# Filler products of TensorE at the start of a four-block network: one group of seven in place of three groups

### What is the reference?

```python
x = x + 0.5 * ffn(layernorm(x), W)            # W reduced to its signs
x = x + ssm(layernorm(x), A, B, C, D)         # complex diagonal recurrence over 512 steps
x = x + 0.5 * ffn(layernorm(x), W)
x = x + 0.5 * moe(layernorm(x), ...)          # 8 experts, top 2, hidden 176, relu squared, and a shared expert
x = x + attention(layernorm(x), Wq, Wk, Wv, Wo)   # linear attention, 16 heads
x = x + 0.5 * moe(layernorm(x), ...)
...
def layernorm(x, eps=1e-05):
    m = jnp.mean(x, axis=-1, keepdims=True)
    v = jnp.var(x, axis=-1, keepdims=True)
    return (x - m) / jnp.sqrt(v + eps)
```

### What was edited?

`WARM` becomes one group of seven at an assumed 1.4 us. A filler is assumed to take 0.43 us in place of 0.22 us where TensorE's assumed free time is before 6.6 us, and a group of fewer than two products is not issued. In TensorE's queue the thirteen products ahead of the first transposes become seven. `filled` and `release` in the code of a group put a semaphore increment on its last two products.

```diff
--- before.py
+++ after.py
@@ -305,8 +305,10 @@
     "table_first": (VECTOR, 4.9, [1.6]), "table": (VECTOR, 4.9, RUN_US), "up_weights": (SCALAR, 10.7, [1.45]),
     "shared_weights": (SCALAR, 11.7, [0.45]), "down_weights": (SCALAR, 13.5, [1.45])}
 
-WARM = [(1.3, 6)]
+WARM = [(1.4, 7)]
 PRODUCT_US = 0.22
+FIRST_PRODUCT_US = 0.43
+FIRST = 6.6
 SETUP_RANK = dict.fromkeys(("table_base", "table_bound", "table_root", "table_first", "table"), 150.0)
 X_LOADED = [4.4, 5.6, 6.6, 8.2]
 
@@ -342,7 +344,7 @@
             rank[me] = SETUP_RANK.get(name, 1e3) + BOOST.get(name, 0.0) + FINE.get((name, min(i, 6)), LEVEL)[0]
     for i, (start, products) in enumerate(WARM):
         me = (None, "warm", (i, products))
-        todo[me], before[me], begin[me], rank[me] = ({TENSOR: Cost(products * PRODUCT_US)}, [("warm", i)], [("warm", i)]), [], start, -1e3
+        todo[me], before[me], begin[me], rank[me] = ({TENSOR: Cost(products * FIRST_PRODUCT_US)}, [("warm", i)], [("warm", i)]), [], start, -1e3
     before[None, "signs", 0].append((None, "sign_means", 0))
     for name, earlier in (("table_bound", "table_base"), ("table_root", "table_bound"), ("table_first", "table_root"), ("table", "table_first")):
         before[None, name, 0].append((None, earlier, 0))
@@ -397,12 +399,14 @@
 
             kept = sorted(range(BANKS), key=lambda j: bank_free[j])[:len(fills)]
             spare = [j for j in range(BANKS) if bank_free[j] <= engine_free[TENSOR] and j not in kept]
-            if spare:
-                j, products = spare[-1], int((at - engine_free[TENSOR]) * FILL / PRODUCT_US)
+            product = FIRST_PRODUCT_US if engine_free[TENSOR] < FIRST else PRODUCT_US
+            products = int((at - engine_free[TENSOR]) * FILL / product)
+            if spare and products > 1:
+                j = spare[-1]
                 order[TENSOR].append((None, "warm", (warmed, products)))
                 bank_of[None, ("warm", warmed)] = (j, turns[j])
                 turns[j] += 1
-                bank_free[j] = engine_free[TENSOR] + products * PRODUCT_US + 2.5 * HOP[TENSOR]
+                bank_free[j] = engine_free[TENSOR] + products * product + 2.5 * HOP[TENSOR]
                 warmed += 1
         engine_free[engine] = at + engines[engine].busy
         end[me] = at + engines[engine].done
```

### What does the profiler show before the change?

The page is one execution under the profiler, slowest core; times in us unless marked ns, Lnnn a source line. Parts: engine busy times, 40 slices in busy tenths (PEclk is TensorE's granted clock), DMA queues, the critical chain, the costliest instruction groups (busy, mean ns, idle before and its releaser), DMA issues.

```text
span 175.2 us, 4316 instructions
## 1 busy us (share of the span) xinstructions
PE 162.6 (93%) x1454; PEld 123.0 (70%) x1454; DVE 141.9 (81%) x534; ACT 115.5 (66%) x220; POOL 92.5 (53%) x165
## 2 busy tenths in 40 slices
PE   6996789788999979999999999999999999999992
PEld 2592436575577857877588889678877886878891
DVE  0599999999899999974799993599848996868770
ACT  3766140165695559899979696667796588489181
POOL 2063186977622635780770298637944764852600
PEclk9999889999999999999999999999999999999998
DMA  5970000000000000000000000000000010110011
GB/s 147 343 313 7 0 0 4 0 0 0 6 2 0 2 4 0 6 0 0 4 0 0 4 0 4 2 0 4 0 2 4 0 32 4 60 34 0 11 55 60
DMA packets 5317, 4.86 MB, mean 28 GB/s; under 512 B 432, under 2 KB 4784, under 8 KB 5296
## 3 DMA queue, kind: packets, MB, share of 16 engines
q1 hardware_dynamic: 5152, 4.37, 7.6%
q10 hardware_dynamic: 144, 0.22, 0.3%
HBM read 3.54 MB, written 1.05 MB: 26 GB/s over the span
## 4 chain that ended last, share of the span: by engine, by line
PE 66%; DVE 19%; POOL 7%; issue 5%; ACT 2%; DVEq 0%; POOLq 0%
PE bank L765 9%; PE bank L738 9%; PE bank L718 9%; PE bank L703 4%; PE bank L784 4%; PE bank L750 4%; PE bank L637 4%; DVE stats L1151 3%; PE bank L684 3%; PE bank L756 3%; PE bank L646 3%; PE bank L807 2%; DVE x L1172 2%; PE bank L707 2%; PE bank L822 2%
## 5 line engine op out<-in xcount | busy, mean ns | idle before, releaser
L1270 DVE SCALAR_TENSOR_TENSOR work<-bank,picked 128x512 bf16<-128x512 f32 (+1 forms) x72 | 42.2, 621 | 3.3 <-PE bank L718 3.0
L930 ACT ACTIVATE work<-bank 128x1024 bf16<-128x1024 bf16 x32 | 32.5, 1030 | 11.2 <-PE bank L738 11.2
L1031 POOL TENSOR_TENSOR work<-grown,picked 128x512 bf16<-128x512 f32 x24 | 24.5, 1040 | 19.3 <-ACT grown L923 10.7
L738 PE MATMUL bank<-ident_b,work 128*128 128x128 bf16 x352 | 26.4, 219 | 1.0 <-DVE work L1270 1.0
L1003 POOL TENSOR_SCALAR rstd<-moments 128x4 f32<-128x4 f32 x24 | 7.0, 292 | 37.3 <-DVE moments L1156 36.9
L738 PEld LDWEIGHTS bank<-ident_b,work 128*128 128x128 bf16 x352 | 21.6, 98 | 6.6 <-DVE work L1270 2.4
L718 PE MATMUL bank<-up_w,xl 128*128 128x512 bf16 (+1 forms) x96 | 26.1, 362 | 0.0
L1151 DVE BATCH_NORM_STATS2 stats<-x 128x6 f32<-128x128 f32 x96 | 21.9, 279 | 4.7 <-DMA x<-in_u 4.6
L892 ACT ACTIVATE xn<-x,rstd 128x128 f32<-128x128 f32 x34 | 14.4, 488 | 16.0 <-POOL rstd L1012 16.0
L765 PE MATMUL bank<-down_w,work 128*128 128x128 bf16 x352 | 24.2, 219 | 0.5 <-ACT work L930 0.5
L765 PEld LDWEIGHTS bank<-down_w,work 128*128 128x128 bf16 x352 | 21.6, 98 | 3.3 <-ACT work L930 0.7
(11 more groups left out here) (125 smaller groups left out, 321.4 us busy)
## 6 DMA issues: line engine op xcount, KB each, us to landing
x<-in_u SPq DMA_DIRECT2D x4, 256.0 KB, 4.9
out<-x SPq DMA_DIRECT2D x8, 128.0 KB, 1.8
pack_up<-in_up SPq DMA_DIRECT2D x1, 704.0 KB, 7.8
pack_down<-in_down SPq DMA_DIRECT2D x1, 704.0 KB, 9.1
pack_ssm<-in_ssm SPq DMA_DIRECT2D x1, 320.0 KB, 6.2
pack_attention<-in_attention SPq DMA_DIRECT2D x1, 256.0 KB, 9.2
pack_moe<-in_moe SPq DMA_DIRECT2D x1, 229.0 KB, 7.8
pack_first<-in_first ACTq DMA_DIRECT2D x1, 216.0 KB, 3.5
```

The lines of the kernel that those rows point to most:

```text
L738: last = nc.tensor.transpose(y[:, P * k:P * (k + 1)], hid[b][:, t, P * u:P * (u + 1)], ident_b[:])
L930: ins = nc.scalar.activation(hidT[b][:, g, 0:E, :], y.rearrange("p (u c) -> p u c", u=E), ACT.Square)
L1031: nc.gpsimd.tensor_tensor(h, g, weights, ALU.mult).then_inc(done["weigh_grown"][POOL][b], 1)
L1270: release(nc.vector.scalar_tensor_tensor(out=h, in0=u, scalar=0.0, in1=weights, op0=ALU.max, op1=ALU.mult), b, "up", n, t, j)
```

### How long did it take before?

| | |
|---|---|
| time, 3 runs | median 178.68 us (176.96 to 178.68) |
| the profiled execution's own time | 177.01 us |
| its span | 175.2 us, 4316 instructions |
| TensorE products busy | 162.6 us (93%) |
| VectorE busy | 141.9 us (81%) |
| ScalarE busy | 115.5 us (66%) |
| GpSimd busy | 92.5 us (53%) |
| chain that ended last, by engine | PE 66%, DVE 19%, POOL 7%, issue 5%, ACT 2% |

### Faster or slower?

| | before | after |
|---|---|---|
| median of 20 executions each | 176.91 us (175.78 to 178.72) | 175.44 us (174.96 to 176.79) |
| the profiled execution's own time | 177.01 us | 175.17 us |
| its span | 175.2 us, 4316 instructions | 173.4 us, 4304 instructions |
| TensorE products busy | 162.6 us (93%) | 159.2 us (92%) |
| VectorE busy | 141.9 us (81%) | 141.9 us (82%) |

The account below looks back on a forecast made before the run. The prediction took in-order TensorE, with its fillers, to hold the first block's path and VectorE to bind from there; of 2.1 us won, 1.7 was carried: 178.68 - 1.7 = 177.0 us, 8 times in 10 between 174.8 and 180.0.

Parts of the forecast that it names:

- Seven fillers end at 4.45 us, and the transposes start at about 4.6: TensorE's queue at the first block: 1.44 + 7 x 0.43 = 4.45 us, so the first transposes start 2.1 us earlier.
- From there VectorE binds, and what it begins earlier moves what follows: After the first transposes: VectorE busy 4.53 of 4.60 us, later 15.30 of 16.00, its queue in fixed order.
- the forecast's own row: Profile row of the kernel before that the prediction cited for VectorE as binding engine: busy 4.53 of 4.60 us.
- Some of the lead turns into waits for blocks of x: First block's path: last block of x lands only at 9.89 us, so of 2.1 us about 1.7 is carried.
- the 0.4 us taken off for x: Part of the 2.1 us earlier start not counted as carried (1.7 us), for VectorE's waits for blocks of x.
- A filler costs 0.43 us: Fillers ahead of the first transposes: 2.13/5 = 0.43 us each, against 0.23 us at 13 us.
- The base: Whole kernel: time before the change taken as 178.68 us, from which 1.7 us was subtracted.
- The plan may be reordered, by 1 to 2 us either way: Plan ordering every engine: 0.01 us in an early start can swap later steps, perhaps 1 to 2 us either way.
- The rival: with fewer fillers the doubled durations last until about 13 us: First real TensorE products stay slow, about 181.2 us; no chance of its own, slower by over 1% had 0.18.
- The forecast's price of 4.6 us: In the slower case, the early stretch's 4.60 us of TensorE products cost 4.6 us more, less the 2.1 won.
- the three classes: Chances for the whole kernel: faster by over 1% 0.42, within 1% 0.40, slower by over 1% 0.18.

### Why the forecast had the right cause and direction, and which of its sizes were off

**The main cause.** Six fillers fewer stand ahead of TensorE's first transposes. In the two traces the transposes start 2.33 us earlier (4.44 instead of 6.77 us), VectorE's first copy 1.85 us earlier, and its last work 1.84 us earlier. With seven fillers in the old plan and its old banks the kernel took 175.81 us, 0.9949 of the time before, as the whole change did (0.9954). With thirteen put back into the new plan it took 176.85 us, with ten 176.44, against 175.44 with seven. The count is the cause; the banks and the grouping show no part in it, and one above about 0.6 us would have shown.

**Seven fillers end at 4.45 us, and the transposes start at about 4.6.** Right: they started at 4.44, where x had landed at 4.33. In two other executions, one with seven fillers in the old plan and one with two in the new, x landed at 4.6 us and they started at 4.7: with so few fillers it is x that is waited for.

**From there VectorE binds, and what it begins earlier moves what follows.** Right in the main: it is busy for 15.44 of the 16 us from 16 to 32 us, and a scan at 25 us keeps 1.85 us of lead. From 8.4 to 13 us the forecast's own row did not show it, as TensorE was busy there for all of the 4.60 us and VectorE for 4.53. A kernel with two early fillers does show it: its TensorE products ran at half speed until about 9.6 us and delayed VectorE by 0.13 us.

**Some of the lead turns into waits for blocks of x.** In the two traces this step failed. The wait for the last block grew, from 0.19 to 1.03 us for the weight loads and from none to 0.79 us for the products, but it was TensorE's, which had idle time to give; VectorE lost 0.01 us. What kept the lead at 1.85 us, below the 2.33 of TensorE, was the first four transposes: they ran at half speed, 1.08 us instead of 0.60. That this loss of 0.48 us is close to the 0.4 us taken off for x is luck. In another execution, of the old plan with its thirteen early fillers and longer later groups, x did reach VectorE: it waited 0.27 us for a block, and of 1.22 us of lead over the kernel before at the first copy 0.90 were left at the end.

**A filler costs 0.43 us.** This price was taken from one execution and treated as fixed. It holds for the fillers up to about 4.2 us, but the later ones, which are the six that the change removes, cost 0.43 or 0.22 us, as TensorE's speed rises at a different moment in each execution. With the later idle stretches filled in both kernels, the thirteen were done at 5.55 us in the profiled execution, and the change was worth 1.24 us in the medians. So 1.7 us stands nearer to the 1.84 us of the two traces, in one of which the fillers were slow to the last and in the other x was early, than to the 1.47 us that the medians of 20 executions say.

**The base.** The forecast of 177.0 us was 178.68 less 1.7. The three executions behind 178.68 had two with the long delay that nine of 20 show; over 20 the median is 176.91. The third was at 176.96 and the profiled execution at 177.01: two values 1.7 us apart were there to be seen and to be asked about. The measured 175.44 us lies 1.56 us below the forecast, inside the range of 174.8 to 180.0. The base was 1.77 us too high, and the effect of 1.7 us was 0.23 us too large, which took a little of that back: 1.54 us, and the rest is rounding. The range was wide enough for this: that 175.44 us lies in it says little of the effect. Of the three classes the likeliest was "faster by over 1%", at 0.42; it came out within 1%, at 0.40.

**The plan may be reordered, by 1 to 2 us either way.** It was not: no step but fillers changed its place. The 106 changed bank choices cost and gave nothing that can be seen, with the old banks and seven fillers at 0.9949 of the time before.

**The rival: with fewer fillers the doubled durations last until about 13 us, and the time is about 181.2 us.** The mechanism exists and is small in the traces. With seven fillers the first transposes took 1.08 us instead of 0.60 and the next four 0.60. With two the doubled durations lasted until about 9.6 us, and the kernel took a median of 175.59 us, 0.15 more; but four of its twelve executions took 176.92 to 177.94 us, where none of 20 with seven was above 176.79, and that is not explained. TensorE has idle time in this stretch and VectorE hardly any, so TensorE's slow products are paid for mostly by its own idle time. The forecast's price of 4.6 us set every product of the stretch on the path. The Trainium skill, page "TensorE: Matmul & The Clock Gate", section "What's actually happening", says that a clock gate lets half the pulses through by default and that activity releases it, at a point that varies by 500 ns either way with the moment at which the first product lands. The traces agree on the gate: fillers of 512 columns are 0.43 us apart and later 0.22. They show a wider variation: the first of thirteen fillers started at 1.44 us each time, and the change of pace came at about 4.2 us in one execution and after 6 us in two others.

**What the forecast had nothing on.** Half-speed stretches of 3.4 us come up later too in some executions, behind TensorE's idle pieces of about 1.8 and 0.78 us at 16 to 27 us. In others the same pieces have none behind them, as in the profiled execution of the new kernel; what decides is not shown. In the kernel before one lay at 20 to 24 us, where VectorE had work in hand, and cost nothing. In an execution with seven fillers in the old plan one lay at about 26 to 29 us, stretched four products from 1.88 to 3.53 us, made VectorE wait 1.88 us, and delayed it by 1.68 us. With the two later filler groups made longer in the new kernel, six executions lay between 175.30 and 175.47 us, where the new kernel as it is spreads from 174.96 to 176.79; in the old kernel the same step took away the executions near 178.6 us and left a spread of 175.83 to 177.41. So these stretches, or something else that goes with the idle pieces, make most of the spread of the new kernel and the largest steps of the old one. That is argued from the mean clock and from these two runs, since no execution near 178.6 us of the old kernel was profiled. It may be a part of the difference between the medians, but not of the gain in the traces, in which the stretch cost VectorE nothing.

### What carries over to other kernels?

Fillers ahead of the first real product should end where its data lands; each one more moves the whole kernel by nearly its own length when another engine is packed from there on (three more moved it by 1.17 us in the traces). Here two had nearly the median of seven, but a third of their executions were 1.3 us or more slower. Fillers can be worth something later too, in idle pieces just ahead of products that the packed engine waits for: in the new kernel they left the median as it was, 175.43 us, and brought six executions to within 0.2 us of each other; in the old one they took away the slowest. A median of three executions whose values lie 1% apart is not a base: look for what the slower ones have in common before taking it.

### What did the runs show of the hardware?

The moment at which TensorE's first products double their pace moved by 2 us or more between executions that had been busy with the same fillers since 1.44 us: about 4.2 us in one, after 6 us in two others. The profile's granted clock reads 1.00 in that early stretch, as in this row of the kernel before (bounds and length; busy us and instructions of PE, PEld, DVE, ACT, POOL; granted clock; DMA share; GB/s):

```profile
1.40:7.00 5.60, 5.56 (x16) 2.19 (x17) 0.87 (x4) 3.65 (x15) 0.37 (x8) 1.00 0.89 254
```

Yet its products of 512 columns are 0.43 us apart, twice their later 0.22; the durations are what shows this first slow phase (1.2 of 2.4 GHz). Later half-speed stretches do show in the granted clock, and each of the three that were profiled had a length of 3.4 us. Such a stretch cost nothing in one execution and 1.7 us in two, by whether VectorE had other work in its queue at that moment.
